# A top-two mixture of experts in units of three, three and two half sets instead of four, two and two, with the low parts, tables and gates of VectorE moved

## The chip, the cores and the metric

The program runs on one core of one Trainium2 chip. The metric is the device time of one execution in microseconds. Before the change three executions took 279.44, 279.63 and 281.62 us (median 279.63 us).

## The reference

`x` is 16 images of 32 channels and 32 x 32 pixels, in float32. Two layers are added to it, one after the other.

- **First layer.** Each pixel's 32 channels are normalised. Patches of 2 x 2 pixels become 4096 tokens of 128 values. A router (128 x 8) gives each token its best two of 8 experts, and a softmax over these two gives two gates. Expert e computes `h = token @ w1[e]` (128 x 512), multiplies the first half of h by the sigmoid of the second, and multiplies that by `w2[e]` (256 x 128). The two outputs, weighted by the gates, are added to the token.
- **Second layer.** Each pixel is normalised again. In every image each of 16 experts takes its 8 best pixels, pools them, runs a small network with a GELU on the pooled vector, and adds the result back to those pixels.

All products are wanted in float32 accuracy, so the kernel splits each operand into a high and a low part.

## The kernel before, in words

The images come in four **sets** of four images. Each set has two **half sets** and eight **token tiles** of 128 tokens, so there are 8 half sets of four tiles and 32 tiles. SyncE (SP) issues most DMAs, GpSimd (POOL) the indirect ones, and each engine works through its own instructions in the order written.

**The front.** For each half set TensorE multiplies the pixels by a matrix that centres them and gives router logits (`mix`, L1081) and transposes the patches (`patches`, L1090). ScalarE squares and takes roots. VectorE reduces, divides and writes the normalised tokens `xn` (`half`, L759; its first instruction is the variance L740). After every two half sets `top_two` (L780 to L792) picks two experts per token, TensorE counts with a row of small matmuls how many tokens of each expert come earlier (`place_slots`, L1093), and `slots_of` (L797, L801) turns this into a row number in DRAM for every token and choice. `send` (L470) then scatters each tile of `xn` twice, once for each choice, into the DRAM tensor `slot_x` with one indirect DMA each (L476): 64 sends, in order, on POOL.

**Units.** In `slot_x` the rows are sorted by expert within a **unit**, and padded with zeros to tiles of 128 rows (`pad`, on SP's queue, L352, after `pads_ready`). Before the change `UNIT_SETS = ((0, 1), (2,), (3,))`: unit 0 holds sets 0 and 1, units 1 and 2 one set each. That gives 39, 23 and 23 expert tiles, so 43 pairs of tiles with one to spare. `tile_table` (L804 to L826) works out on VectorE which expert and which rows each tile has; `back_rows` (L829) where each token finds its outputs.

**The weights.** ScalarE writes the high parts of w1 (in four pieces) and of w2 (in one) between its work on half sets. VectorE writes the low parts after everything else of the front: four instructions of 128 x 1024 for w1 (L868) and one of 128 x 2048 for w2 (L871), both with two inputs in SBUF. Then it makes `gate_bd` (L905).

**The steps.** In a loop of 43 pairs, SP loads two tiles of `slot_x` (L376, up to 8 tiles ahead), TensorE transposes them (`rows`, L1167), multiplies by w1 in three products (`up`, L1174 to L1176), transposes the gated product (`mid`, L1184) and multiplies by w2 (`down`, L1195 and L1197). ScalarE takes the sigmoid and high parts, VectorE the gated product (L884), the low parts (L879, L889) and the sum (L899). SP stores each tile 14 tiles later (LAG). TensorE enters the loop with

```python
            pe.wait_ge(lo_ready, 5)
            pe.wait_ge(gate_bd_ready, 1)
```

and SP's first load of a unit with

```python
                        sp.wait_ge(table_ready, u + 1)
                        sp.wait_ge(x_sent[u], 16 * TOPK * SET_TILES * len(UNIT_SETS[u]))
                        sp.wait_ge(pads_stored[u], 16 * (EXP1 + 1))
```

so the loop begins when all sends of unit 0 have landed. SP's queue is in order: all pads of all units are issued ahead of the first load, and a load that waits holds up the stores behind it.

**After the steps.** POOL gathers each token's two outputs (`gather_back`, L490: 64 indirect DMAs in order of half sets, a unit at a time once its last tile is stored), ScalarE multiplies by the gates, VectorE adds, and the second layer follows, first bound by VectorE and then by TensorE.

Of the kernel before, what the change touches and what calls it, by code (L numbers as in the profile page):

```python
# [7 lines left out]
Q = PATCH * PATCH  # L8
# [14 lines left out]
UNIT_SETS = ((0, 1), (2,), (3,))  # L23
UNITS = len(UNIT_SETS)
UNIT_OF = tuple(u for s in range(SETS) for u in range(UNITS) if s in UNIT_SETS[u])
# [13 lines left out]
GBUF, OBUF, LAG = 8, 6, 14  # L39


def metaformer_moe_kernel(nc, x, router_w, w1, w2, gate_w, gate_b, weight1, weight2, out):
# [15 lines left out]
    with ctx:  # L58
# [3 lines left out]
        def sem(name):  # L62
# [56 lines left out]
                                  for i in range(3))  # L119
        hot_slots = room2[:, 3 * NTE:3 * NTE + TOPK * SET_TILES * EXP1].rearrange("p (k t e) -> p k t e", k=TOPK,  # L120
                                                                                e=EXP1)
        tile_cmp, tile_gap = (room2[0:1, i * NTE:i * NTE + max(UNIT_TILES) * EXP1].rearrange("p (t e) -> p t e", e=EXP1)
                              for i in (4, 6))
# [91 lines left out]
        def half_tiles(buf, n):  # L215

            s, j = n // 2, n % 2
            return buf[:, s * SET_TILES:(s + 1) * SET_TILES, :].rearrange("p (b j) d -> p j b d", j=2)[:, j]
# [31 lines left out]
        slot_bank = bank[:, 7, 0:SET_TILES * EXP1].rearrange("p (t e) -> p t e", e=EXP1)  # L250

        def count_bank(u):

            return bank[:, 7, (SET_TILES + u) * EXP1:(SET_TILES + u + 1) * EXP1]
# [9 lines left out]
        def set_tiles(ap, s):  # L264

            return ap[:, s * SET_TILES:(s + 1) * SET_TILES]
# [36 lines left out]
        def by_expert(ap):  # L303

            return ap.unsqueeze(1).to_broadcast([P, SET_TILES, EXP1])
# [7 lines left out]
        def _(sp):  # L313
# [91 lines left out]
        def _(pool):  # L405
# [64 lines left out]
            def send(s):  # L470

                pool.wait_ge(half_ready, 2 * (s + 1))
                pool.wait_ge(slots_ready, s + 1)
                for t in range(s * SET_TILES, (s + 1) * SET_TILES):
                    for k in range(TOPK):
                        nc.gpsimd.indirect_dma_start(  # L476
                            slot_x[:, :], bass.IndirectOffsetOnAxis(ap=slot_i[:, k, t:t + 1], axis=0), xn[:, t, :],
                            None).then_inc(x_sent[UNIT_OF[s]], 16)

# [6 lines left out]
            def gather_back(i):  # L486

                n, b, k = i // (SET_IMG * TOPK), i // TOPK % SET_IMG, i % TOPK
                t = n // 2 * SET_TILES + 2 * b + n % 2
                nc.gpsimd.indirect_dma_start(  # L490
                    back[:, t, k, :], None, slot_rows[UNIT_OF[n // 2]][:, :],
                    bass.IndirectOffsetOnAxis(ap=back_i[:, k, t:t + 1], axis=0)).then_inc(back_loaded[n][b // 2], 16)

            for s in range(SETS):
                send(s)
            for s in range(SETS):
                if s == UNIT_SETS[UNIT_OF[s]][0]:
                    unit_stored(UNIT_OF[s])
                for i in range(s * 2 * SET_IMG * TOPK, (s + 1) * 2 * SET_IMG * TOPK):
                    gather_back(i)  # L500
# [3 lines left out]
        def _(act):  # L504
# [89 lines left out]
            def by_gate(n, i):  # L594

                act.wait_ge(back_loaded[n][i], 16 * 2 * TOPK)
                for b in (2 * i, 2 * i + 1):
                    t = n // 2 * SET_TILES + 2 * b + n % 2
# [117 lines left out]
        def _(dve):  # L716
# [55 lines left out]
            def pick(s, k):  # L772

                link(nc.vector.tensor_reduce(col[:, k, s * SET_TILES:(s + 1) * SET_TILES], set_tiles(ranks, s), AX.X,
                                             ALU.max))
                return nc.vector.tensor_tensor(
                    set_tiles(hot[:, k], s), by_expert(rank8[:, :]),
                    spread(col[:, k, s * SET_TILES:(s + 1) * SET_TILES], EXP1), ALU.is_equal)

            def top_two(s):  # L780

                top, second = (col[:, i, s * SET_TILES:(s + 1) * SET_TILES] for i in (6, 2))
                own, rank = set_tiles(shifted, s), set_tiles(ranks, s)
                link(nc.vector.tensor_reduce(top, set_tiles(logits, s), AX.X, ALU.max))
                link(nc.vector.tensor_tensor(own, set_tiles(logits, s), spread(top, EXP1), ALU.subtract))
                link(nc.vector.scalar_tensor_tensor(rank, own, 0.0, by_expert(rank8[:, :]), ALU.is_equal, ALU.mult))
                link(pick(s, 0))
                link(nc.vector.scalar_tensor_tensor(own, set_tiles(hot[:, 0], s), LOWEST, own, ALU.mult, ALU.add))
                link(nc.vector.tensor_reduce(second, own, AX.X, ALU.max))
                link(nc.vector.tensor_tensor(rank, own, spread(second, EXP1), ALU.is_equal))  # L790
                link(nc.vector.tensor_tensor(rank, rank, by_expert(rank8[:, :]), ALU.mult))
                pick(s, 1).then_inc(hot_ready, 1)  # L792

            def slots_of(s):

                dve.wait_ge(slots_psum, s + 1)
                link(nc.vector.tensor_tensor(  # L797
                    hot_slots[:, :, :, :], hot[:, :, s * SET_TILES:(s + 1) * SET_TILES, :],
                    slot_bank.unsqueeze(1).to_broadcast([P, TOPK, SET_TILES, EXP1]), ALU.mult))
                with nc.allow_low_precision(reason="one term of each sum is a slot number below 2^24, the others are 0"):  # L800
                    nc.vector.reduce_sum(slot_i[:, :, s * SET_TILES:(s + 1) * SET_TILES], hot_slots[:, :, :, :], AX.X  # L801
                                         ).then_inc(slots_ready, 1)

            def tile_table(u):  # L804

                count, a = count_bank(u), UNIT_START[u]
                b = UNIT_START[u + 1] if u + 1 < UNITS else TABLE
                span = slice(a, b)
                nc.vector.tensor_scalar(need_i[:, 0, u], count, float(P - 1), None, ALU.add).then_inc(dve_step, 1)
                steps[0] += 1  # L810
                nc.vector.tensor_tensor(pad_row[:, u], count[0:1], region_row[0:1, u], ALU.add).then_inc(pads_ready, 1)
                dve.wait_ge(dve_step, steps[0])
                link(nc.vector.tensor_scalar(need_i[:, 1, u], need_i[:, 0, u], 7, None, ALU.logical_shift_right))
                link(nc.vector.tensor_copy(tiles_of[:, u], need_i[:, 1, u]))
# [14 lines left out]
            def back_rows(u):  # L829

                a, b = UNIT_SETS[u][0] * SET_TILES, (UNIT_SETS[u][-1] + 1) * SET_TILES
# [16 lines left out]
            for s in range(SETS):  # L848
# [12 lines left out]
            link(nc.vector.tensor_scalar(col[:, 4, :], col[:, 3, :], 1.0, None, ALU.add))  # L861
            link(nc.vector.reciprocal(gates[:, 0, :], col[:, 4, :]))
            nc.vector.tensor_tensor(gates[:, 1, :], col[:, 3, :], gates[:, 0, :], ALU.mult)

# [47 lines left out]
            for p in range(n + 2):  # L912
                if p + 1 < n:
                    part_x(p + 1)
# [482 lines left out]
```

## Time and profile before

| | |
|---|---|
| median of three executions | 279.63 us |
| the profiled execution | 280.29 us, of which its span is 278.6 us |
| busy share of the span: PE, DVE, ACT, POOL | 73%, 67%, 52%, 50% |
| chain that ended last, by engine | PE 59%, DVE 17%, POOL 13%, issue 6%, DMA 3%, ACT 2% |
| mean granted TensorE clock | 0.871 of full speed |

PE is TensorE, PEld its weight loads, DVE VectorE, ACT ScalarE, POOL GpSimd and SPq the DMA queue that SyncE issues to. All times are microseconds from the start of the span. A busy share is a mean over three very different stages: the front (to 70.7), the loop (to 204.0) and the rest.

### The profile page before, as it was taken

The page shows a single profiled execution, that of the slowest core. Times are in us where ns is not written, and L with a number is a line of the kernel's source. Part 1 is how long each engine was busy: PE and PEld are TensorE (multiplying, and loading weights), DVE is VectorE, ACT ScalarE, POOL GpSimd, SP SyncE. Part 2 cuts the span into 40 slices and gives each one's busy share as a digit, 9 for nine tenths or more (in the row PEclk, how much of TensorE's full clock was granted, in tenths as well). Part 3 has the DMA queues.
Part 4 walks back from the last instruction along what each step waited for, and adds up shares of the span by engine and source line. Part 5 has one row for each costly group of instructions (what it writes and reads, how often), then busy time and mean ns, then how long its engine had stood idle before and what let it go on. Part 6 is the DMA issues. An engine that isn't in the chain of part 4 may idle for free.

```text
span 278.6 us, 4777 instructions
## 1 busy us (share of the span) xinstructions
PE 204.0 (73%) x1378; PEld 169.8 (61%) x1378; DVE 187.7 (67%) x433; ACT 143.6 (52%) x320; POOL 139.6 (50%) x180
## 2 busy tenths in 40 slices
PE   2966332000799999999999999999812652999995
PEld 2856222000589889889898898898712221756861
DVE  1698997950269756757667667667569989967442
ACT  4534463200246556556566565565567879465501
POOL 7817777887777772000057777777617760000000
PEclk9999755555599999999999999999995696699999
DMA  7996953301524444333345455543311120000404
GB/s 236 251 221 153 278 170 118 104 28 60 156 86 138 147 145 122 86 86 86 95 117 149 133 147 142 149 135 107 105 46 48 51 55 1 0 1 2 151 0 151
DMA packets 42005, 31.03 MB, mean 111 GB/s; under 512 B 8044, under 2 KB 36732, under 8 KB 41980
## 3 DMA queue, kind: packets, MB, share of 16 engines
q1 hardware_dynamic: 37752, 22.32, 29.1%
q0 software_dynamic: 4096, 8.40, 10.4%
q8 instruction: 12, 0.20, 0.3%
q14 instruction: 13, 0.11, 0.1%
q10 hardware_dynamic: 132, 0.02, 0.0%
HBM read 15.63 MB, written 15.07 MB: 110 GB/s over the span
## 4 chain that ended last, share of the span: by engine, by line
PE 59%; DVE 17%; POOL 13%; issue 6%; DMA 3%; ACT 2%; SPq 0%; DVEq 0%; POOLq 0%
POOL slot_x L476 13%; PE bank L1195 10%; PE bank L1174 8%; PE bank L1175 7%; PE bank L1176 7%; PE bank L1184 6%; PE bank L1167 4%; PE bank L1197 4%; PE bank L1328 3%; PE bank L1259 2%; DVE gsum L951 2%; DVE xn L952 2%; DVE xn L965 2%; DVE xa L939 2%; PE bank L1081 1%
## 5 line engine op out<-in xcount | busy, mean ns | idle before, releaser
L490 POOL DMA_INDIRECT room<-slot_rows,back_i x64 | 61.3, 958 | 60.2 <-DMA slot_rows<-room 41.3
L476 POOL DMA_INDIRECT slot_x<-xn,slot_i x64 | 67.0, 1047 | 25.2 <-issue 19.2
L884 DVE TENSOR_TENSOR room<-bank,room 128x512 f32<-128x512 f32 x43 | 29.7, 691 | 41.4 <-ACT room L570 41.4
L570 ACT ACTIVATE room<-bank 128x512 f32<-128x512 f32 x43 | 25.7, 597 | 44.8 <-PE bank L1176 43.9
L1195 PE MATMUL bank<-w_parts,hs_hi 128*128 x172 | 45.2, 340 | 1.6 <-DVE room L899 1.6
L1174 PE MATMUL bank<-w_hi,xs_hi 128*128 x86 | 38.8, 452 | 0.0
L1197 PE MATMUL bank<-w_parts,hs_lo 128*128 x172 | 38.5, 224 | 0.0
L1167 PE MATMUL bank<-ident,room 128*128 128x128 f32 x86 | 18.3, 294 | 23.4 <-DMA room<-slot_x 22.4
L1175 PE MATMUL bank<-w_lo,xs_hi 128*128 x86 | 35.0, 408 | 0.0
L1176 PE MATMUL bank<-w_hi,xs_lo 128*128 x86 | 34.9, 405 | 0.0
L1195 PEld LDWEIGHTS bank<-w_parts,hs_hi 128*128 128x128 f32 x172 | 32.6, 189 | 1.9 <-issue 1.9
L1197 PEld LDWEIGHTS bank<-w_parts,hs_lo 128*128 128x128 f32 x172 | 33.1, 192 | 0.0
L889 DVE TENSOR_TENSOR hs_lo<-bank,hs_hi 128x512 fp32r<-128x512 f32 x43 | 29.3, 681 | 0.4 <-ACT hs_hi L574 0.4
L566 ACT CAST xs_hi<-bank 128x256 fp32r<-128x256 f32 x43 | 16.3, 380 | 20.8 <-PE bank L1167 20.8
L879 DVE TENSOR_TENSOR xs_lo<-bank,xs_hi 128x256 fp32r<-128x256 f32 x43 | 17.9, 417 | 13.3 <-ACT xs_hi L566 13.3
L1184 PE MATMUL bank<-ident,room 128*128 128x128 f32 x172 | 25.8, 273 | 0.1
L574 ACT CAST hs_hi<-bank 128x512 fp32r<-128x512 f32 x43 | 25.0, 582 | 0.4 <-PE bank L1184 0.4
L1184 PEld LDWEIGHTS bank<-ident,room 128*128 128x128 f32 x172 | 21.4, 140 | 6.2 <-DVE room L884 0.3
L1167 PEld LDWEIGHTS bank<-ident,room 128*128 128x128 f32 x86 | 9.2, 145 | 24.3 <-DMA room<-slot_x 22.8
L579 ACT COPY cross<-bank 128x256 f32<-128x256 f32 x43 | 16.0, 372 | 12.3 <-PE bank L1197 12.3
L899 DVE TENSOR_TENSOR room<-bank,cross 128x256 f32<-128x256 f32 x43 | 17.9, 417 | 2.4 <-ACT cross L579 2.4
L1176 PEld LDWEIGHTS bank<-w_hi,xs_lo 128*128 128x128 f32 x86 | 16.8, 195 | 4.2
(179 smaller groups left out, 365.7 us busy)
## 6 DMA issues: line engine op xcount, KB each, us to landing
room<-slot_x SPq DMA_DIRECT2D x86, 64.0 KB, 1.9
slot_rows<-room SPq DMA_DIRECT2D x86, 64.0 KB
room<-in_L_conv_w_dram SPq DMA_DIRECT2D x4, 512.0 KB, 12.3
out_dram<-room SPq DMA_DIRECT2D x8, 256.0 KB, 2.0
xa<-in_x_dram SPq DMA_DIRECT2D x3, 512.0 KB, 7.2
slot_x<-zeros SPq DMA_DIRECT2D x3, 512.0 KB
slot_x<-zeros SPq DMA_DIRECT2D x24, 64.0 KB
slot_x<-xn,slot_i POOLq DMA_INDIRECT x64, 2.4
```

What stands on the lines that cost most here:

```text
L476: nc.gpsimd.indirect_dma_start(slot_x[:, :], bass.IndirectOffsetOnAxis(ap=slot_i[:, k, t:t + 1], axis=0), xn[:, t, :], None).then_inc(x_se ...
L490: nc.gpsimd.indirect_dma_start(back[:, t, k, :], None, slot_rows[UNIT_OF[n // 2]][:, :], bass.IndirectOffsetOnAxis(ap=back_i[:, k, t:t + 1 ...
L570: nc.scalar.activation(sig[:, p % 2], up_banks(p)[:, :, HID:UP], ACT.Sigmoid).then_inc(sig_ready, 1)
L884: nc.vector.tensor_tensor(glu[:, p % 2], up_banks(p)[:, :, 0:HID], sig[:, p % 2], ALU.mult).then_inc(glu_ready, 1)
L889: nc.vector.tensor_tensor(hs_lo[:, p % 2].rearrange("p a n -> p (a n)"), bank[:, 5 + p % 2, :], hs_hi[:, p % 2].rearrange("p a n -> p (a n ...
L1167: last = nc.tensor.transpose(bank[:, 0, a * P:(a + 1) * P], rows_in[:, t % GBUF, :], ident[:, :])
L1174: mm(o, x_hi, w1_hi[:, bass.ds(offs[a], UP)], start=True, stop=False)
L1175: mm(o, x_hi, w1_lo[:, bass.ds(offs[a], UP)], start=False, stop=False)
L1176: last = mm(o, x_lo, w1_hi[:, bass.ds(offs[a], UP)], start=False, stop=True)
L1184: last = nc.tensor.transpose(bank[:, 5 + p % 2, i * P:(i + 1) * P], glu[:, p % 2, a, k * P:(k + 1) * P], ident[:, :])
L1195: mm(down_bank[:, a], h_hi, w2_flat[:, bass.ds(offs[a] + k * 2 * D, 2 * D)], start=(k == 0), stop=False)
L1197: last = mm(down_bank[:, a, 0:D], h_lo, w2_flat[:, bass.ds(offs[a] + k * 2 * D, D)], start=False, stop=(k == 1))
```

## The change

Units become runs of half sets, and a new level, the **batch**, is what `top_two`, `place_slots`, `slots_of` and `send` work on: half sets 0 and 1; 2; 3 to 5; 6 and 7. Unit 0 is batches 0 and 1, unit 1 batch 2, unit 2 batch 3. The tiles of a half set lie side by side now. `tile_table` is split into `unit_counts` (four instructions up to `tiles_of`, with the pads) and the table proper (from the scan L815 on). The low parts are cut into 8 and 4 pieces, and TensorE gets 24 dummy transposes of `ident` (`WARM`).

```diff
-UNIT_SETS = ((0, 1), (2,), (3,))
+HALF_TILES = SET_TILES // 2
+UNIT_HALVES = ((0, 3), (3, 6), (6, 8))
+BATCH_HALVES = ((0, 2), (2, 3), (3, 6), (6, 8))
...
-UNIT_TILES = tuple(TOPK * SET_TILES * len(sets) + EXP1 - 1 for sets in UNIT_SETS)
+UNIT_TILES = tuple(TOPK * HALF_TILES * (b - a) + EXP1 - 1 for a, b in UNIT_HALVES)
...
+WARM = 24
...
-                        sp.wait_ge(x_sent[u], 16 * TOPK * SET_TILES * len(UNIT_SETS[u]))
+                        sp.wait_ge(x_sent[u], 16 * TOPK * (unit_tiles(u)[1] - unit_tiles(u)[0]))
...
-            def send(s):
+            def send(i):
-                pool.wait_ge(half_ready, 2 * (s + 1))
-                pool.wait_ge(slots_ready, s + 1)
-                for t in range(s * SET_TILES, (s + 1) * SET_TILES):
+                pool.wait_ge(half_ready, BATCH_HALVES[i][1])
+                pool.wait_ge(slots_ready, i + 1)
+                for t in range(*batch_tiles(i)):
...
+            def unit_counts(u):
+                nc.vector.tensor_scalar(need_i[:, 0, u], count_bank, float(P - 1), None, ALU.add).then_inc(dve_step, 1)
                 steps[0] += 1
+                nc.vector.tensor_tensor(pad_row[:, u], count_bank[0:1], region_row[0:1, u], ALU.add
+                                        ).then_inc(pads_ready, 1)
...
+            def tile_table(u):
+                a, b = UNIT_START[u], UNIT_START[u + 1] if u + 1 < UNITS else TABLE
+                span = slice(a, b)
+                dve.wait_ge(dve_step, steps[0])
                 link(nc.vector.tensor_tensor_scan(end_of[:, u], one_chain[:, :], tiles_of[:, u], 0.0, ALU.mult, ALU.add))
...
-            for s in range(SETS):
-                if s + 1 < SETS:
-                    link(half(2 * s + 2))
-                slots_of(s)
-                if s == UNIT_SETS[UNIT_OF[s]][-1]:
-                    tile_table(UNIT_OF[s])
-                if s + 1 < SETS:
-                    link(half(2 * s + 3))
-                    top_two(s + 1)
-            ins = nc.vector.tensor_scalar(col[:, 5, :], col[:, 2, :], 0.0, None, ALU.add)
-            ins.then_inc(second_ready, 1)
-            dve.wait_ge(exp_ready, 1)
-            ... (three instructions that make the gates)
-            for i in range(4):
-                w = slice(i * EXP1 * UP // 4, (i + 1) * EXP1 * UP // 4)
-                dve.wait_ge(hi_ready, i + 1)
+            link(half(2))
+            slots_of(0)
+            top_two(1)
+            link(half(3))
+            slots_of(1)
+            unit_counts(0)
+            link(half(4))
+            tile_table(0)
+            link(half(5))
+            top_two(2)
+            link(half(6))
+            slots_of(2)
+            unit_counts(1)
+            link(half(7))
+            top_two(3)
+            nc.vector.tensor_scalar(col[:, 5, :], col[:, 2, :], 0.0, None, ALU.add).then_inc(second_ready, 1)
+            w_pieces = 8
+            for i in range(w_pieces):
+                w = slice(i * EXP1 * UP // w_pieces, (i + 1) * EXP1 * UP // w_pieces)
+                dve.wait_ge(hi_ready, i // 2 + 1)
                 nc.vector.tensor_tensor(w1_lo[:, w], w1_raw[:, w], w1_hi[:, w].bitcast(fp32),
                                         ALU.subtract).then_inc(lo_ready, 1)
+                if i == 1:
+                    slots_of(3)
+                    unit_counts(2)
             dve.wait_ge(hi_ready, 5)
-            (one instruction for the low part of w2)
+            for i in range(4):
+                w = slice(i * EXP1 // 2, (i + 1) * EXP1 // 2)
+                ... (the same on w2_parts[:, w] and w2_raw[:, w])
+            def make_gates():
+                dve.wait_ge(exp_ready, 1)
+                ... (the three instructions that make the gates)
...
             for p in range(n + 2):
                 if p + 1 < n:
                     part_x(p + 1)
+                if p in (1, 2):
+                    tile_table(p)
+                if p in (4, 5, 6):
+                    back_rows(p - 4)
+                if p == 7:
+                    make_gates()
                 if p < n:
                     gated(p)
                 if 1 <= p <= n:
                     part_h(p - 1)
                 if p >= 2:
                     finish_rows(p - 2)
-                if 2 <= p < 2 + UNITS:
-                    back_rows(p - 2)
...
-            for s in range(SETS):
-                ... (mix, place_slots and patches by sets)
+            mix(4)
+            place_slots(0)
+            patches(3)
+            mix(5)
+            place_slots(1)
+            patches(4)
+            mix(6)
+            patches(5)
+            mix(7)
+            place_slots(2)
+            patches(6)
+            patches(7)
+            place_slots(3)
...
-            pe.wait_ge(lo_ready, 5)
+            pe.wait_ge(lo_ready, 4)
+            for _ in range(WARM):
+                nc.tensor.transpose(bank[:, 1, 0:P], ident[:, :], ident[:, :])
+            pe.wait_ge(lo_ready, 12)
             pe.wait_ge(gate_bd_ready, 1)
```

The gathers and the adds of the last stage go by half sets in the same way; their number and order of half sets stay. The units have 31, 31 and 23 tiles, again 43 pairs.

## Rows read from the trace of the kernel before

**Rows 1.** The chain that ended last, at the loop: start, length, what.

```profile
68.17 0.37 SPq L376
68.73 1.96 DMA room<-slot_x
70.73 0.49 PE bank L1167
...
80.24 0.44 PE bank L1184 x4
...
195.42 0.44 PE bank L1184 x4
```

**Rows 2.** Timeline of POOL, sends: start, length, instruction, idle time before it.

```profile
20.62 1.19 POOL L476 DMA_INDIRECT slot_x<-xn,slot_i  x1 [5.96 <-DVE slot_i L801]
...
49.95 0.95 POOL L476 DMA_INDIRECT slot_x<-xn,slot_i  x1 [0.30 <-issue]
51.21 1.78 POOL L476 DMA_INDIRECT slot_x<-xn,slot_i  x1 [0.30 <-issue]
...
55.56 4.48 POOL L476 DMA_INDIRECT slot_x<-xn,slot_i  x1 [0.30 <-issue]
...
65.39 0.96 POOL L476 DMA_INDIRECT slot_x<-xn,slot_i  x1 [0.31 <-issue]
```

**Rows 3.** Timeline of DVE in the front.

```profile
14.27 0.22 DVE L784 TENSOR_REDUCE col<-room 128x8 f32<-128x64 f32 x1
...
16.99 0.68 DVE L740 TENSOR_REDUCE gvar<-square 128x16 f32<-128x512 f32 x1
...
19.07 0.29 DVE L797 TENSOR_TENSOR room<-hot,bank 128x128 f32<-128x128 bf16 x1
...
19.59 0.68 DVE L740 TENSOR_REDUCE gvar<-square 128x16 f32<-128x512 f32 x1
...
27.13 0.16 DVE L809 TENSOR_SCALAR need_i<-bank 128x8 int32<-128x8 f32 x1
...
27.74 0.18 DVE L815 TENSOR_TENSOR_SCAN end_of<-one_chain,tiles_of 128x8 f32<-128x8 f32 x1
...
30.47 0.67 DVE L740 TENSOR_REDUCE gvar<-square 128x16 f32<-128x512 f32 x1
...
50.94 4.62 DVE L868 TENSOR_TENSOR w_lo<-room,w_hi 128x1024 fp32r<-128x1024 f32 x4
55.48 3.78 DVE L871 TENSOR_TENSOR w_parts<-room,w_parts 128x2048 fp32r<-128x2048 f32 x1
```

**Rows 4.** Timeline of SP in the front, the pads.

```profile
32.08 19.78 SPq L352 DMA_DIRECT2D slot_x<-zeros  x24
```

**Rows 5.** Timeline of POOL, gathers of the last stage.

```profile
199.92 0.94 POOL L490 DMA_INDIRECT room<-slot_rows,back_i  x1 [0.30 <-issue]
207.71 0.94 POOL L490 DMA_INDIRECT room<-slot_rows,back_i  x1 [6.85 <-DMA slot_rows<-room]
...
216.93 1.14 POOL L490 DMA_INDIRECT room<-slot_rows,back_i  x1 [0.30 <-issue]
```

**Rows 6.** Timeline of DVE in the last stage.

```profile
216.56 0.69 DVE L952 SCALAR_TENSOR_TENSOR xn<-gsum,xa 128x512 f32<-128x512 f32 x1
```

**Rows 7.** Stretches: length, busy per engine, granted clock, DMA share, GB/s.

```profile
72.00:77.00 5.00, 4.88 (x14) 3.90 (x15) 1.46 (x4) 1.23 (x3) 3.78 (x5) 0.50 0.47 144
77.00:78.00 1.00, 1.00 (x4) 0.73 (x3) 0.06 (x1) 0.00 (x0) 0.71 (x1) 0.57 0.52 156
100.00:200.00 100.00, 99.89 (x679) 88.89 (x677) 65.93 (x136) 58.12 (x135) 49.74 (x54) 1.00 0.44 120
204.10:207.00 2.90, 0.00 (x0) 0.00 (x0) 2.52 (x9) 2.88 (x10) 0.00 (x0) 1.00 0.22 60
207.00:208.00 1.00, 0.00 (x0) 0.00 (x0) 0.93 (x3) 1.00 (x1) 0.29 (x1) 0.78 0.00 0
```

**Rows 8.** Groups by line, the dummy transposes of the last stage.

```profile
L1276 PE MATMUL bank<-ident 128*128 128x128 f32 x24 | 3.5, 277 | 0.0
```

More of the change, by code:

```diff
@@ L488, in gather_back @@
                 n, b, k = i // (SET_IMG * TOPK), i // TOPK % SET_IMG, i % TOPK
-                t = n // 2 * SET_TILES + 2 * b + n % 2
+                t = n * HALF_TILES + b
                 nc.gpsimd.indirect_dma_start(
-                    back[:, t, k, :], None, slot_rows[UNIT_OF[n // 2]][:, :],
+                    back[:, t, k, :], None, slot_rows[UNIT_OF_HALF[n]][:, :],
                     bass.IndirectOffsetOnAxis(ap=back_i[:, k, t:t + 1], axis=0)).then_inc(back_loaded[n][b // 2], 16)
-            for s in range(SETS):
-                send(s)
-            for s in range(SETS):
-                if s == UNIT_SETS[UNIT_OF[s]][0]:
-                    unit_stored(UNIT_OF[s])
-                for i in range(s * 2 * SET_IMG * TOPK, (s + 1) * 2 * SET_IMG * TOPK):
+            for i in range(BATCHES):
+                send(i)
+            for u in range(UNITS):
+                unit_stored(u)
+                a, b = unit_tiles(u)
+                for i in range(a * TOPK, b * TOPK):
                     gather_back(i)
@@ L597, in by_gate @@
                 for b in (2 * i, 2 * i + 1):
-                    t = n // 2 * SET_TILES + 2 * b + n % 2
+                    t = n * HALF_TILES + b
                     for k in range(TOPK):
@@ L770, in half, with pick @@
                                             AX.X)
[L772 to L788, printed above, removed]
+            def pick(i, k):
+                (a, b), n = batch_tiles(i), batch_tiles(i)[1] - batch_tiles(i)[0]
+                link(nc.vector.tensor_reduce(col[:, k, a:b], ranks[:, a:b], AX.X, ALU.max))
+                return nc.vector.tensor_tensor(hot[:, k, a:b], by_expert(rank8[:, :], n),
+                                               spread(col[:, k, a:b], EXP1), ALU.is_equal)
@@ new lines, in top_two @@
+            def top_two(i):
+                (a, b), n = batch_tiles(i), batch_tiles(i)[1] - batch_tiles(i)[0]
+                top, second, own, rank = col[:, 6, a:b], col[:, 2, a:b], shifted[:, a:b], ranks[:, a:b]
+                link(nc.vector.tensor_reduce(top, logits[:, a:b], AX.X, ALU.max))
+                link(nc.vector.tensor_tensor(own, logits[:, a:b], spread(top, EXP1), ALU.subtract))
+                link(nc.vector.scalar_tensor_tensor(rank, own, 0.0, by_expert(rank8[:, :], n), ALU.is_equal, ALU.mult))
+                link(pick(i, 0))
+                link(nc.vector.scalar_tensor_tensor(own, hot[:, 0, a:b], LOWEST, own, ALU.mult, ALU.add))
@@ L789, in top_two @@
                 link(nc.vector.tensor_reduce(second, own, AX.X, ALU.max))
                 link(nc.vector.tensor_tensor(rank, own, spread(second, EXP1), ALU.is_equal))
[L791 to L796, printed above, removed]
+                link(nc.vector.tensor_tensor(rank, rank, by_expert(rank8[:, :], n), ALU.mult))
+                pick(i, 1).then_inc(hot_ready, 1)
@@ L800, in slots_of @@
                 with nc.allow_low_precision(reason="one term of each sum is a slot number below 2^24, the others are 0"):
[L801 to L809, printed above, removed]
+                    nc.vector.reduce_sum(slot_i[:, :, a:b], hot_slots[:, :, 0:n, :], AX.X).then_inc(slots_ready, 1)
@@ L877, in part_x @@
+            def make_gates():
+                dve.wait_ge(exp_ready, 1)
+                link(nc.vector.tensor_scalar(col[:, 4, :], col[:, 3, :], 1.0, None, ALU.add))
+                link(nc.vector.reciprocal(gates[:, 0, :], col[:, 4, :]))
+                nc.vector.tensor_tensor(gates[:, 1, :], col[:, 3, :], gates[:, 0, :], ALU.mult)
             def part_x(p):
```

107 lines of the change are left out of this document (49 added, 58 removed).

## The prediction

> **What bounds the kernel now.** I read the chain of waits first, since it names what sets the end. Until 70.7 us it is a row of sends on POOL, then the landing of the first tile; from there to 204 it is TensorE [rows 1]. Mids follow each other at (195.42 - 80.24)/39 = 2.953 us per step, and TensorE is busy 99.89 of 100 us in the loop [rows 1, 7]: both kernels have 43 pairs, so 43 steps at that price. What remains is when the loop starts, how its first steps run, and what follows it.
>
> The second view is POOL's timeline [rows 2]. The reader should see a row of scatters, 1.26 us from start to start (49.95 to 51.21), nothing but issue between them. Unit 0 has 32. The 24th starts at 49.95; the 32nd, eight later, at 65.39 and not at 49.95 + 8 x 1.263 = 60.05: 5.34 us are lost. The sends at 51.21 and 55.56 took 1.78 and 4.48 us instead of 0.95.
>
> The third view, VectorE's timeline, shows why [rows 3]. Its low parts, two SBUF inputs each, run from 50.94 to 55.5 in four instructions of 1.135 us pitch and from 55.48 to 59.26 in one. The send of 55.56 ends at 60.04, 0.95 before which is 59.09, just ahead of the end of that instruction. The send of 51.21 gets through at 52.99 - 0.95 = 52.04, the end of the first of the four, although the next follows at once. So a send that starts inside such an instruction waits for its end, and then gets in. The last stage shows it at the size of the new pieces: the gather of 216.93 takes 1.14 instead of 0.94 us beside a 128x512 instruction that runs from 216.56 to 217.25 [rows 5, 6].
>
> The Trainium skill, "SBUF — State Buffer", section "Who interferes with whom", says that a VectorE instruction with two SBUF inputs contends with GpSimd's SBUF reads and that the loser blocks for the whole instruction, but also that a `tensor_tensor` was not seen to stall a DMA. By the second half the sends would lose nothing (the third rival's 266.1); by the first they lose what I add below. The rows agree with the first: 4.48 us.
>
> **The change, part by part.**
>
> *Fewer sends ahead of the loop: 10.1 us.* Unit 0 waits for 24 sends instead of 32: 8 x 1.263 = 10.1. They start at 20.62 as before, since half set 2 and the first `slots_of` keep their place.
>
> *Low parts in pieces: 2.9 us.* When do they run? VectorE's order is the old one up to 19.59 [rows 3]. Prices: a half set 19.07 - 16.99 = 2.08 (the last, without a variance, 1.5); top two over 8 tiles 16.99 - 14.27 = 2.72; eleven instructions of 32 values more or fewer at 1.135/1024 us a value make it 3.1 at 12 tiles and 2.3 at 4; slots 0.52, counts 27.74 - 27.13 = 0.61, table 30.47 - 27.74 = 2.73 at 39 tiles, by its four wide instructions 2.45 at 31 and 2.3 at 26. Four half sets 8.3, one of 1.5, tops 2.3 + 3.1 + 2.7, two slots and counts 2.3, one table 2.45: 22.7, with 0.2 of waiting for TensorE's counts the pieces begin at 42.5. Eight at 0.6 and four at 3.78/4 = 0.95, with slots and counts (1.1) after the second, end at 52.2; `gate_bd` 0.4 more. So sends 18 to 24 lie beside them. I lay them over the pieces, each waiting for the end of the piece in which it starts: 0.57, 0, 0.41, 0.54, 0.28, 0.69, 0: 2.5 us. The bounds are 0 and 6 us (rivals below); 2.5 is nearest to what the gather at 216.93 shows, 0.2 in 0.69. The 24th send starts at 49.95 + 2.5 = 52.4 instead of 65.39: the loop starts **13.0 us** earlier. From the last send's start to the first load it is 68.17 - 65.39 = 2.78, to the first transpose 70.73 - 65.39 = 5.34, now at 57.8.
>
> *What else could be late.* VectorE's end, 59.3 before and 52.6 now, is 5 us ahead of 57.8; if the sends were free it would be the next bound. SP issues all pads ahead of its first load, and the last eight wait for the counts of unit 2, now at 44.5; at 19.78/24 = 0.82 each they are out by 51.1, ahead of 55.2 [rows 4]. TensorE's counting for batch 2 is wider (12 tiles) and is the 0.2 above. The split gates and counts add no instruction.
>
> *Tables in the steps: +1.3 us.* In the loop VectorE is busy 65.93% [rows 7], so 1.0 us of each step is free. Tables of 2.45 and 2.3 now stand ahead of the gated product in steps 1 and 2; behind them in VectorE's queue wait that product, the low part of the last one and the sum, and TensorE waits for all three. At half clock step 1 has room (VectorE busy 1.46 of 5.0 us at 72 to 77 [rows 7]), so the first table hides; of the second, 2.3 - 1.0 = 1.3 us stands out. Nothing to 2.75 (both, less two free microseconds) are the bounds. Back rows and gates, in steps 4 to 7, hide as the back rows did in steps 2 to 4. The tables of units 1 and 2 are first asked for at tile 28, some 40 us later.
>
> *The dummy transposes: 0.* Before, TensorE began the loop at half clock, 0.50 from 72 on, and rose at 77.86 (0.57 over 77 to 78) [rows 7]: 5.9 us of work that would take 2.9 at full clock. The 24 transposes start when four pieces are done, 46.0, and take 3.5 us at full clock [rows 8], at most 7 at half: they end at 49.5 to 53. TensorE is then idle to 57.8, 4.8 us or more. After the loop TensorE stopped before 204.1 and the clock fell at 207.8 [rows 7], 3.7 us later. So the loop most likely starts at 1.2 GHz again. By "TensorE: Matmul & The Clock Gate" (Part 4) of the Trainium skill, transposes don't count as TensorE activity, so that the clock would not rise at all; no row here tests that alone, and the sum is the same.
>
> *Units of 31, 31 and 23 tiles: 0.* The gathers of unit 1 are 24 instead of 16, at 1.25 us 30 us. Its last tile is 12 pairs, 35.4 us, ahead of unit 2's, whose gathers begin at 207.71, so POOL is idle 5.4 us in between instead of 6.85 [rows 5]. The rest follows the end of the loop as before.
>
> **Sum.** The profiled execution took 280.29 us (span 278.6 and 1.7 around it). -13.0 + 1.3 = -11.7 gives 268.6. The median stands 0.66 below the profiled one; I take half of that: **268.3 us**. Its own range, with the send delays from 1 to 4 us and the tables from 0.5 to 2, is 266 to 270.5.
>
> **Rivals.**
> 1. *The clock holds.* If the transposes end late or the sends early, the loop starts at full clock. Then 2.9 us are won, but VectorE has no room in step 1, and both tables stand out (2.75): 280.29 - 13.0 - 0.15 = 267.1. Against it stands the idle time of 4.8 us.
> 2. *The pieces shut POOL out.* If back-to-back pieces leave no gap, the send caught at 44.8 waits to 52.2, and the 24th starts at 58.5, 6.9 earlier than before: 280.29 - 6.9 + 1.3 = 274.7. Against it: the send of 51.21 got in between two pieces.
> 3. *The pieces cost nothing.* As the 0.22 us instructions of the front delay no send [rows 2, 3], pieces of 0.6 might not either: the 24th send at 49.95, -15.4 + 1.3 gives 266.1, with a held clock 264.7. Against it: the gather of 216.93.
> 4. *Slower.* SP's first load of unit 1, tile 31, waits for sends 25 to 48, with stores and further loads queued behind it. They start at 53.7 and at 1.263 each let the load go at 85.5; TensorE wants the tile in pair 15, at 57.8 + 15 x 2.95 = 102. Only beyond 16.5 us of delay does it stall, and to eat the 11.7 as well the sends must come 28 us late, 2.4 us each. Then 281 or more, 283 at 2.5 us each. For it: one send took 4.48. Against it: VectorE's loop products read PSUM, and POOL's 49.74 busy us of 100 there hold only sends and gathers of ordinary length.
>
> **How the numbers follow.** Forecast 0.57, rival 1 0.20, rival 2 0.08, rival 3 0.11, rival 4 0.04. The range, 264.5 to 271.5, takes in the forecast's own and rivals 1 and 3, and leaves out rivals 2 and 4 and some of the edges. About 1% (2.8 us) is what a measurement of this kernel can tell from no change. Faster than that are the forecast and rivals 1 to 3, 0.95 with a little off for a rival 2 that runs longer; slower 0.03; within it 0.02.
>
> **What would show it.** In the trace after: the 24th send starts near 52.4, and sends 18 to 24 take 0.95 to 1.65 us in the steps of the pieces; the first load goes out 2.8 us later, and VectorE's low parts end 2 us or more ahead of that; the granted clock is 0.50 in the first step; mids are 2.95 apart from step 5 on, with one or two longer gaps before. A first transpose later than 60, a loop that waits for tile 31, or a last stage that is not 74.5 us after the loop's end would prove a step wrong.

## The result and the profile after

The changed kernel took 267.49 us (median of four, 266.04 to 270.29); the kernel before, run beside it, 280.62. The ratio is 0.9516 with a 95% interval of 0.9443 to 0.9589. The profiled execution took 266.04 us; its span is 264.3 us, against 278.6 before.

The chain of waits at the loop's entry (start, length, what):

```profile
50.00 2.29 DMA slot_x<-xn,slot_i
52.84 1.76 DMA room<-slot_x
...
54.95 0.54 PE bank L1200 x2
```

The first load is issued at 52.84 instead of 68.17 [rows 1]: 15.3 us earlier, where 13.0 was forecast. POOL's timeline (start, length, instruction, idle time before it) shows the 24th send, the one at 50.00, and what happened around it:

```profile
43.45 0.96 POOL L484 DMA_INDIRECT slot_x<-xn,slot_i  x1 [0.31 <-issue]
44.72 1.19 POOL L484 DMA_INDIRECT slot_x<-xn,slot_i  x1 [0.30 <-issue]
46.21 0.96 POOL L484 DMA_INDIRECT slot_x<-xn,slot_i  x1 [0.30 <-issue]
47.47 0.96 POOL L484 DMA_INDIRECT slot_x<-xn,slot_i  x1 [0.30 <-issue]
48.73 0.96 POOL L484 DMA_INDIRECT slot_x<-xn,slot_i  x1 [0.30 <-issue]
50.00 0.96 POOL L484 DMA_INDIRECT slot_x<-xn,slot_i  x1 [0.30 <-issue]
51.26 1.58 POOL L484 DMA_INDIRECT slot_x<-xn,slot_i  x1 [0.30 <-issue]
53.14 1.65 POOL L484 DMA_INDIRECT slot_x<-xn,slot_i  x1 [0.30 <-issue]
```

Of the sends of unit 0 only the one at 44.72 lost anything, 0.23 us; the two that lost 0.6 and 0.7 belong to unit 1. VectorE's timeline in the same stretch:

```profile
39.48 0.25 DVE L756 RECIPROCAL rstd<-std 128x16 f32<-128x16 f32 x1 [1.22 <-ACT std L545]
...
43.78 1.29 DVE L880 TENSOR_TENSOR w_lo<-room,w_hi 128x512 fp32r<-128x512 f32 x2
...
46.18 3.87 DVE L880 TENSOR_TENSOR w_lo<-room,w_hi 128x512 fp32r<-128x512 f32 x6
49.98 4.03 DVE L888 TENSOR_TENSOR w_parts<-room,w_parts 128x512 fp32r<-128x512 f32 x4
53.94 0.33 DVE L929 TENSOR_TENSOR gate_bd<-bank,own 128x64 f32<-128x64 f32 x2
```

Six pieces take 49.98 - 46.18 = 3.80 us, 0.633 each; two of them are 1.267, and one send follows another by 1.263. Three sends start 0.01 to 0.02 us after a piece does (the middle piece at 47.45), and the fourth as the w2 pieces begin. The first and the last of these three pieces, seen one at a time:

```profile
46.18 0.74 DVE L880 TENSOR_TENSOR w_lo<-room,w_hi 128x512 fp32r<-128x512 f32 x1
...
48.72 0.74 DVE L880 TENSOR_TENSOR w_lo<-room,w_hi 128x512 fp32r<-128x512 f32 x1
```

The three pieces beside which a send starts take 0.74 us, the shortest of the eight 0.678: here the piece gives way, by 0.06 us, and the send goes ahead. The reader should compare 46.21 with 46.18 and 48.73 with 48.72. The stretch is part of the step: a piece with no send beside it lets the next start after 0.602 us, one with a send after 0.668, together 1.27; two undisturbed pieces would take 1.20.

At the other end of VectorE's work there is little room left: `gate_bd` is done at 54.3, TensorE starts at 54.95. Then come the first steps. TensorE's timeline, transposes of the gated product (mids):

```profile
61.27 0.60 PE L1217 MATMUL bank<-ident,room 128*128 128x128 f32 x4
...
64.25 0.66 PE L1217 MATMUL bank<-ident,room 128*128 128x128 f32 x4 [0.76 <-DVE room L908]
...
68.06 0.66 PE L1217 MATMUL bank<-ident,room 128*128 128x128 f32 x4 [0.39 <-DVE room L908]
...
71.82 0.60 PE L1217 MATMUL bank<-ident,room 128*128 128x128 f32 x4
...
74.77 0.60 PE L1217 MATMUL bank<-ident,room 128*128 128x128 f32 x4
```

They are 2.98, 3.81 and 3.76 us apart, and 2.95 only from the fourth on; in the kernel before no two were more than 3.0 apart after the first. From the first load to the fifth mid it is 74.77 - 52.84 = 21.93 us, before 89.01 - 68.17 = 20.84 (the fifth mid in TensorE's timeline of the kernel before):

```profile
89.01 0.60 PE L1184 MATMUL bank<-ident,room 128*128 128x128 f32 x4
```

So of the 15.3 us 1.1 is given back, and 14.2 remain. After the loop, from VectorE's first add to the end, it is 73.8 us in both. The span is 14.3 shorter.

I use three marks of each profile from here on: the **first load** issued, the **fifth mid**, and the end.

| kernel | first load | fifth mid | between | span | ratio to before (95%) |
|---|---|---|---|---|---|
| before | 68.17 | 89.01 | 20.84 | 278.6 | |
| changed | 52.84 | 74.77 | 21.93 | 264.3 | 0.9516 (0.9443 to 0.9589) |
| e1_no_warm | 52.79 | 75.32 | 22.53 | 264.8 | 0.9502 (0.9442 to 0.9561) |
| e2_tables_later | 53.27 | 73.17 | 19.90 | 263.0 | 0.9432 (0.9373 to 0.9490) |
| e3_warm_40 | 53.01 | 74.59 | 21.58 | 265.7 | 0.9488 (0.9425 to 0.9551) |
| e4_later_warm_40 | 53.30 | 72.71 | 19.41 | 262.2 | 0.9365 (0.9306 to 0.9425) |
| e5_big_pieces | 57.26 | 80.02 | 22.76 | 269.6 | 0.9619 (0.9574 to 0.9664) |
| e6_six_pieces | 55.52 | 78.11 | 22.59 | 269.0 | 0.9598 (0.9545 to 0.9650) |
| e7_units_only | 53.07 | 79.14 | 26.07 | 268.7 | 0.9624 (0.9571 to 0.9677) |
| e8_rest_only | 63.99 | 86.16 | 22.17 | | 0.9876 (0.9837 to 0.9915) |
| e9_no_gap | 53.13 | 72.76 | 19.63 | 264.5 | 0.9483 (0.9410 to 0.9557) |
| e10_later_no_warm | 53.14 | 72.83 | 19.69 | | 0.9456 (0.9412 to 0.9500) |
| e11_spread_no_gap | 53.17 | 71.12 | 17.95 | 262.0 | 0.9343 (0.9279 to 0.9406) |
| e12_spread_no_warm | 54.02 | 74.05 | 20.03 | 264.0 | 0.9457 (0.9407 to 0.9507) |

The span is left out for e8 and e10, whose profiled executions were slow ones with a low clock in the last stage, which the ratios leave out. The last stage also took 75.2 instead of 73.8 us in the profiles of e3, e6, e9 and e11, so that a difference of about 1.4 us between spans says nothing on the edit; the marks do.

### The profile page after: what moved, and what is told of

The parts are those of the page before. It is cut to its first block, busy times and chain, and to the rows that moved or that the text cites. A ratio compares the mean times of both kernels' runs of the same rounds, so it can differ in the third digit from the quotient of the medians.

```text
span 264.3 us, 4833 instructions
## 1 busy us (share of the span) xinstructions
PE 209.8 (79%) x1402; PEld 174.5 (66%) x1402; DVE 188.3 (71%) x440; ACT 143.9 (54%) x320; POOL 136.2 (52%) x180
## 4 chain that ended last, share of the span: by engine, by line
PE 59%; DVE 27%; issue 4%; POOL 4%; ACT 3%; DMA 2%; DVEq 0%; SPq 0%; POOLq 0%
PE bank L1228 10%; PE bank L1207 7%; PE bank L1209 7%; PE bank L1208 7%; PE bank L1217 6%; PE bank L1200 4%; PE bank L1230 4%; PE bank L1361 3%; POOL slot_x L484 3%; PE bank L1292 2%; DVE xn L979 2%; DVE gsum L978 2%; DVE xn L992 2%; DVE xa L966 2%; PE bank L1108 1%
## 5 line engine op out<-in xcount | busy, mean ns | idle before, releaser
L484 POOL DMA_INDIRECT slot_x<-xn,slot_i x64 | 63.3, 988 | 23.3 <-issue 18.9
L1217 PE MATMUL bank<-ident,room 128*128 128x128 f32 x172 | 25.9, 273 | 1.3 <-DVE room L908 1.2
L1217 PEld LDWEIGHTS bank<-ident,room 128*128 128x128 f32 x172 | 21.2, 140 | 7.8 <-DVE room L908 2.3
L1200 PE MATMUL bank<-ident,room 128*128 128x128 f32 x86 | 17.6, 285 | 2.9 <-DMA room<-slot_x 2.0
L903 DVE TENSOR_TENSOR xs_lo<-bank,xs_hi 128x256 fp32r<-128x256 f32 x43 | 17.8, 415 | 2.6 <-ACT xs_hi L574 2.6
L1208 PEld LDWEIGHTS bank<-w_lo,xs_hi 128*128 128x128 f32 x86 | 16.8, 195 | 2.0
```

What stands on the lines that cost most here:

```text
L484: nc.gpsimd.indirect_dma_start(slot_x[:, :], bass.IndirectOffsetOnAxis(ap=slot_i[:, k, t:t + 1], axis=0), xn[:, t, :], None).then_inc(x_se ...
L1200: last = nc.tensor.transpose(bank[:, 0, a * P:(a + 1) * P], rows_in[:, t % GBUF, :], ident[:, :])
L1208: mm(o, x_hi, w1_lo[:, bass.ds(offs[a], UP)], start=False, stop=False)
L1217: last = nc.tensor.transpose(bank[:, 5 + p % 2, i * P:(i + 1) * P], glu[:, p % 2, a, k * P:(k + 1) * P], ident[:, :])
```

## The experiments

**The units alone.** e7 keeps the new units and puts everything else of VectorE's order back: tables of all units, gates, then uncut low parts ahead of the loop, no dummies.

```diff
             unit_counts(1)
+            tile_table(1)
 ...
+            slots_of(3); unit_counts(2); tile_table(2); (gates); (four pieces for w1, one for w2)
```

> Only the new units and batches: tables of all units ahead of the loop, gates there too, low parts uncut after them as in the kernel before, back rows in steps 2 to 4, no dummy transposes. By the prices of the rows VectorE then ends its low parts and gate matrix at about 59.7, later than the first tile lands (55 to 59), so VectorE is what the loop waits for: first transposes near 59.8, 10.4 us ahead of the kernel before, time 269 to 270.5. Rival B (the eight sends alone carry the gain, VectorE's end does not bind): first transposes at 55 to 56.5, time 265 to 267.

Theory A holds. The first load goes out at 53.07, but TensorE then waits for VectorE until 60.5 (VectorE's timeline, then TensorE's):

```profile
55.81 3.77 DVE L890 TENSOR_TENSOR w_parts<-room,w_parts 128x2048 fp32r<-128x2048 f32 x1
```

```profile
60.52 0.66 PE L1197 MATMUL bank<-ident,room 128*128 128x128 f32 x2 [12.14 <-DVE w_parts L890]
```

The first transposes come 9.7 us earlier than before (60.52 against 70.2). The time was 271.13, a little over the range; the kernel before, run beside it, took 281.73, 1.1 us more than beside the changed kernel. So of the 15.1 us by which the first load comes earlier 9.7 reach TensorE; then VectorE's end at 59.9 binds.

**All but the units.** e8 goes back to four, two and two half sets; on VectorE half sets 3 and 4 and on TensorE `place_slots(1)` move with the batches.

```diff
-UNIT_HALVES = ((0, 3), (3, 6), (6, 8))
-BATCH_HALVES = ((0, 2), (2, 3), (3, 6), (6, 8))
+UNIT_HALVES = ((0, 4), (4, 6), (6, 8))
+BATCH_HALVES = ((0, 2), (2, 4), (4, 6), (6, 8))
```

> All of the change but the units: unit 0 has half sets 0 to 3 (32 sends) again, units 1 and 2 two each. Theory A (the loop waits for the last send of unit 0): the 32nd send starts at 60.1 to 61.5 instead of 65.39 in the kernel before, the first transposes run 4 to 5 us earlier than before, the tables take 1.0 to 1.5 us back, time 275.5 to 277. Rival B (the low parts were the bound before, so that their move alone brings most): 270 or less.

The 32nd send starts at 61.21 and the first transposes run 4.4 us earlier than before (65.79 against 70.2), as theory A has it, and the first steps gave back 1.3 us, which its range had counted. The time of 278.81 is still some 2 us above that range; about 1 us of this is the kernel before, which took 281.73 beside it, and the rest is open. The ratio, 0.9876, is clear of 1 but a change of little more than 1%. Units alone take 3.8% off, the rest alone 1.2%, both 4.8%: about the sum. With the units alone VectorE binds (60.5), with the rest alone the sends (63.99); only both together let the loop begin at 55.

**The size of the pieces.** e5 leaves the low parts uncut in their new place, e6 cuts w1 in six.

```diff
-            w_pieces = 8
+            w_pieces = 4        (e5; and one instruction for w2)
+            w_pieces = 6        (e6; 683 columns, the last 681)
```

> The changed kernel with its low parts uncut: four instructions of 128x1024 (slots and counts of batch 3 after the first) and one of 128x2048. Theory A (a send that starts inside an instruction with two SBUF inputs waits for its end): sends 20 to 24 lose 2 to 5 us together instead of 0.23, one of them takes 2 us or more beside the 128x2048 instruction, the first load goes out at 54.5 to 58 instead of 52.84, the time is 2 to 5 us longer than that of the changed kernel. Rival B (the pieces did nothing, only fewer sends lie there now): sends of 0.95 to 1.3 us, first load within 0.7 us, same time.

> The changed kernel with the low part of w1 in six pieces of 683 columns (681 the last) instead of eight of 512, so that two pieces no longer take as long as one send to the next (1.26 us). Theory A (in the changed kernel the sends fell in step with the pieces: two pieces of 0.63 us are one send's 1.263, and each send came just as a piece began and went ahead of it): out of step, the sends beside the six pieces lose 0.2 to 0.5 us each, 0.6 to 1.6 us up to the 24th instead of 0.23, and the first load goes out that much later. Rival B (a piece of under 0.9 us holds up no send, whatever the phase): 0.3 us or less.

In e5 two sends take 1.96 and 3.44 us, those of unit 0 lose 3.7 together, and the first load goes out at 57.26 (1.1 of it because this execution began its sends at 21.51 instead of 20.42). In e6 (POOL's timeline, then VectorE's) not one of five gets through free:

```profile
45.08 1.58 POOL L484 DMA_INDIRECT slot_x<-xn,slot_i  x1 [0.30 <-issue]
46.97 1.48 POOL L484 DMA_INDIRECT slot_x<-xn,slot_i  x1 [0.30 <-issue]
48.75 1.25 POOL L484 DMA_INDIRECT slot_x<-xn,slot_i  x1 [0.30 <-issue]
50.31 1.42 POOL L484 DMA_INDIRECT slot_x<-xn,slot_i  x1 [0.30 <-issue]
52.04 1.68 POOL L484 DMA_INDIRECT slot_x<-xn,slot_i  x1 [0.30 <-issue]
```

```profile
46.75 3.20 DVE L881 TENSOR_TENSOR w_lo<-room,w_hi 128x683 fp32r<-128x683 f32 x4
49.87 4.02 DVE L889 TENSOR_TENSOR w_parts<-room,w_parts 128x512 fp32r<-128x512 f32 x4
```

They lose 2.6 us together, more than theory A's 1.6: the last two, 1.2 of it, fall beside the w2 pieces, which I had left out. The piece is 0.78 us here (49.87 - 46.75, by four), and 1.263 is no multiple of it. The first load is 2.7 us later than in the changed kernel (0.4 of it from the start of the sends), the time about 3 us longer. So what matters is not only the size of a piece: eight pieces fall in step with the sends, six don't. This is no chance of one execution: in all nine profiles with these pieces and units (the changed kernel, e1 to e4, e9 to e12) the 20th send takes 1.19 to 1.23 us and the next four 0.95 to 0.96. The 20th waits for the end of the second piece (45.07); behind that piece VectorE does the slots and counts for 1.1 us and starts the third at 46.18, just as POOL comes to the 21st at 46.21. From there a send meets the start of every second piece. That the slots and counts take nearly as long as one send to the next is part of this; no run takes them away.

**The tables.** e2 moves them within the steps.

```diff
-                if p in (1, 2):
-                    tile_table(p)
-                if p in (4, 5, 6):
-                    back_rows(p - 4)
+                if p == 0:
+                    tile_table(1)
+                if p in (8, 9, 10, 11):
+                    tile_table(2, range(2 * (p - 8), 2 * (p - 7)))
+                if p in (4, 5, 12):
+                    back_rows({4: 0, 5: 1, 12: 2}[p])
```

> The changed kernel with table 1 moved into step 0, ahead of the first gated product, and table 2 spread over steps 8 to 11, two instructions in each; back rows of unit 2 in step 12. Theory A (the tables held up TensorE by 2.4 us, not by the 1.3 of the forecast): no gap between mids longer than 3.1 us from pair 2 on, the fifth group of mids begins near 72.4 instead of 74.77, and the time falls by 2.0 to 2.6 us, to about 264.5. Rival B (the early steps are late for another reason, loads or the clock): less than 0.7 us.

The fifth mid comes 19.90 us after the first load instead of 21.93, and no two mids are more than 3.0 apart. Theory A holds, at 2.0 us instead of its 2.4; without dummies on both sides (e1 against e10) it is 22.53 - 19.69 = 2.8. The time fell by 2.5 us, to 265.03, as theory A has it.

**The dummy transposes.** e1 takes them out, e3 has 40, e4 is e2 with 40, e10 is e2 with none.

```diff
-WARM = 24
+WARM = 0            (e1, e10)
+WARM = 40           (e3, e4)
```

> The changed kernel without the dummy transposes (WARM = 0). Theory A (the two tables in steps 1 and 2 eat what the clock gives): the granted clock stays at 0.50 from the first transposes of the loop (about 55.0) to about 62.4 instead of 60.05, but the fifth group of mid transposes still begins within 0.3 us of the 74.77 of the changed kernel, and the time stays at 266 to 267.5 us. Rival B (the earlier rise is won time): the fifth group begins 1.0 to 1.3 us later and the time is 1 us or more longer.

> The changed kernel with 40 dummy transposes instead of 24, so that they reach to the landing of the first tile (about 54.9). Theory A (the clock rises at about 53.3 as before and then holds, since TensorE is no longer idle): 1.00 from 53.3 on through the first step, the fifth group of mids at 73.4, 1.35 us earlier, the time about 1.3 us shorter. Rival B (it falls at 56.9 all the same): mids and time as in the changed kernel.

> Both: tables as in the kernel with the moved tables, 40 dummy transposes. Theory A: the two add up but for the room that table 1 loses in step 0 at full clock: the fifth group of mids at 71.4 to 71.9, some 3 us before the 74.77 of the changed kernel, time about 263.5. Rival B (only one of the two counts): as the better of the two kernels with one change.

> The kernel with the moved tables and no dummy transposes: with the tables out of the way the clock's rise is all that differs from 24 or 40 of them. Theory A (the tables hid the clock's worth): it rises about 5.3 us after the first transposes; the fifth group of mids 17.8 to 18.5 us after the first transposes against 17.2 with 40; time 264.5 to 266. Rival B (dummies are worth nothing with the tables moved either): mids and time as with 40.

What the clock did in the changed kernel (stretch and its length, busy time of PE, PEld, DVE, ACT, POOL, granted clock, DMA share, GB/s):

```profile
48.00:53.00 5.00, 4.97 (x24) 4.57 (x22) 5.00 (x8) 0.00 (x0) 3.93 (x4) 0.50 0.49 145
53.00:54.00 1.00, 0.00 (x0) 0.00 (x0) 1.00 (x3) 0.00 (x0) 0.86 (x1) 0.86 0.27 83
...
56.00:57.00 1.00, 0.60 (x3) 0.61 (x4) 0.34 (x1) 0.12 (x1) 0.69 (x2) 0.85 0.50 148
57.00:60.00 3.00, 3.00 (x9) 2.34 (x9) 0.42 (x1) 0.77 (x3) 2.25 (x3) 0.50 0.51 150
60.00:61.00 1.00, 1.00 (x5) 0.76 (x5) 0.89 (x2) 0.34 (x2) 0.84 (x1) 0.95 0.63 194
```

A granted clock of 0.50 is 1.2 GHz, 1.00 is 2.4 GHz, and a value between them is a mean over a stretch in which it changed: 0.85 over 56 to 57 says that it fell at 56.7. It rose to 2.4 GHz at 53.28, when the transposes had just ended (52.97), stood high while TensorE was idle, and fell at 56.7, 0.1 us into the first product; at 60.1 it rose again, during the loop's own work. In e1 it rose at 60.6, and not at 62.4. So the dummies bought 0.5 us of clock in the products and 0.55 us at the fifth mid, between the two theories and nearer to A; the times, 266.98 in e1 and 267.49 in the changed kernel, do not show it. The first rise came 5.7 us after the start of these 24 dummies, but 3.0 us after the start of the same 24 in e2, so that a few tenths from one profile each say little. With 40, which end at 53.81, e3's theory A fell: the clock went down at 57.6, among products that filled TensorE:

```profile
57.00:58.00 1.00, 1.00 (x6) 0.82 (x5) 0.41 (x1) 0.37 (x1) 0.69 (x2) 0.80 0.58 183
58.00:61.00 3.00, 3.00 (x9) 2.32 (x9) 1.11 (x4) 0.86 (x2) 2.39 (x3) 0.50 0.56 175
```

In e4, whose dummies ended at 54.16, it fell at 58.02; in e2, whose ended at 52.31, already at 54.44. In e4 the fifth mid came at 72.71, not at 71.4 to 71.9. Its time, 263.48, is nevertheless as forecast, 1.55 below e2's, of which the profiles show 0.8; the rest is open. e10 against e4 gives 0.3 us between the marks: its fifth mid comes 17.47 us after the first transposes, between the two theories (17.8 or more, and 17.2 as in e4) and nearer to rival B. So with gaps around the first loads the dummies are worth less than 1 us between the marks: -0.2 (e2 against e10), 0.3 (e4 against e10), 0.6 (the changed kernel against e1) and 0.95 (e3 against e1). The time of e10, 266.04, lies 2.6 above that of e4, which these marks do not explain; why is open.

**No gap.** e9 is e4 with 50 dummies and 8 more behind the first tile's transposes. e11 and e12 spread both tables, with and without these dummies.

```diff
             rows(0)
+            for _ in range(8):
+                nc.tensor.transpose(bank[:, 1, 0:P], ident[:, :], ident[:, :])
 ...                                                      (e11, e12)
+                if p in (3, 4, 5, 6):
+                    tile_table(1, range(2 * (p - 3), 2 * (p - 2)))
+                if p in (10, 11, 12, 13):
+                    tile_table(2, range(2 * (p - 10), 2 * (p - 9)))
```

> The kernel with the moved tables, 50 dummy transposes and 8 more after the first tile's transposes, so that TensorE is never idle for more than about 0.5 us from 48 on. Theory A (in the kernels with 24 and 40 the clock fell 3.9 us after the dummies ended because of the gaps around the first loads): it holds at 1.00 from its rise through the first steps, the fifth group of mids comes 16.4 us after the first transposes instead of 17.2 with 40, the time is 0.7 to 1.3 us below that kernel's 263.5. Rival B (it falls within the first steps whatever fills the gap): 17.2 or later and 263 to 264.

> The kernel without a gap in the dummy transposes (clock 1.00 from its rise on), but with both tables spread, two instructions to a step: table 1 in steps 3 to 6, back rows in 7, 8 and 14, gates in 9, table 2 in 10 to 13. Theory A (with table 1 whole in step 0 VectorE took the place of the clock, 0.94 us of waiting for the first gated product): no such wait, the fifth group of mids 17.7 to 18.4 us after the first load is issued, against 19.63 with the table in step 0 and 19.69 without dummies; time 261.8 to 263.5 where the last stage takes no longer than in the changed kernel. Rival B (the first steps are bound by the landing of tiles or by ScalarE): 19 us or more.

> The same spread tables and no dummy transposes at all. Theory A (what the clock at the loop's start is worth shows only where no table stands in the first steps): clock 0.50 to about 60.4, the fifth group of mids 19.4 to 19.9 us after the first load, 1.5 us or more behind the kernel without a gap; time 263.3 to 265.3. Rival B (the clock is worth nothing there): within 0.5 us of the kernel without a gap.

In e9 the clock held from its rise on, yet nothing was won against e4, for two reasons. It rose only at 53.5 (51.2 in e4), so the 50 dummies filled TensorE up to 56.10, and the first transposes came 2.97 us after the first load instead of 2.20. Then TensorE waited for the gated product behind table 1 in step 0:

```profile
47.86 8.40 PE L1201 MATMUL bank<-ident 128*128 128x128 f32 x50 [0.94 <-DVE w_lo L890]
56.10 0.38 PE L1212 MATMUL bank<-ident,room 128*128 128x128 f32 x2
...
61.80 0.65 PE L1229 MATMUL bank<-ident,room 128*128 128x128 f32 x4 [0.94 <-DVE room L918]
```

The clock is theory A's; the fifth mid comes 16.66 us after the first transposes, between A's 16.4 and B's 17.2, and the time, 265.98, is above the ranges of both: the table and the late end of the dummies were missing in my steps. With the tables spread (e11; stretches, then mids):

```profile
53.00:55.00 2.00, 2.00 (x19) 1.80 (x17) 1.73 (x4) 0.00 (x0) 1.70 (x2) 1.00 0.30 88
55.00:57.00 2.00, 1.58 (x12) 1.21 (x12) 0.42 (x1) 0.37 (x1) 1.39 (x3) 1.00 0.46 140
57.00:60.00 3.00, 3.00 (x16) 2.42 (x16) 1.02 (x2) 1.24 (x3) 2.39 (x3) 1.00 0.56 173
```

```profile
60.20 0.61 PE L1231 MATMUL bank<-ident,room 128*128 128x128 f32 x4
...
62.27 0.60 PE L1231 MATMUL bank<-ident,room 128*128 128x128 f32 x4
```

The first two mids are 2.07 apart and the fifth comes 17.95 us after the first load, 4.0 sooner than in the changed kernel and 1.7 sooner than in e9. Of these 1.7 us 0.94 are the wait that is gone; 0.7 are the first transposes, which came 2.24 us after the first load, as the clock rose at 50.9 and the 50 dummies were through at 55.04. Without dummies, e12, it is 20.03: 2.1 us for the clock, which the forecast had priced at 2.9 [rows 7]; in e12 it rose 8.1 us after the first load, in e1 and e10 7.8 and 7.3, so the price is that of these two executions. The times are 263.77 and 265.69 (the latter with a front 0.8 us later), both a little above their ranges. The intervals of e11 (ratio 0.9343) and e4 (0.9365) lie below that of the changed kernel: both beat it, by 1.5 to 2%, and the kernel before.

## Why the prediction was right

The time came out 0.8 us below the forecast, well inside the range, and the end that was forecast moved for the reason given: the loop waits for unit 0's last send. That it came so near is in part luck: the profiled executions fell by 14.3 us where the sum had 11.7, and 266.04 is what rival 3 had (266.1), with its 24th send at 49.95; only the median of all executions lies near 268.3. Step by step:

- **Eight sends fewer, 10.1 us: right.** The 24th starts at 50.00, as in the kernel before (49.95), and the first load follows by 2.84, forecast 2.78.
- **The delays beside the pieces, 2.5 us: mis-sized, 0.23.** This is the step that failed. That a send waits for the end of a running instruction is what the rows said and what e5 and e6 show again. But I let every send wait that starts after a piece, however little. Two of my waits, 0.57 and 0.54 in pieces of 0.6, belong to sends that start 0.03 and 0.06 us into one; in the runs a send that starts 0.01 to 0.03 us in goes ahead, and the piece is stretched, so that two pieces take as long as one send to the next and the following sends meet a start again. e6, out of step, loses 2.6, the size I had. The missing 2.3 us are most of the 2.6 by which the profiled execution beat the sum (268.6 against 266.04). Rival 3 was right on the outcome with a wrong reason: pieces of this size do hold up sends that start later in them.
- **VectorE 5 us ahead of the loop: wrong, 0.7.** Its work ended at 54.3 instead of 52.6, because it waited 1.22 us for a root (L756 above): ScalarE's root of the last half set stands behind a copy of patches and a high part of w1, and the patches behind the wider `place_slots` on TensorE; and pieces were 0.03 to 0.04 us longer each. The low parts ended 1.2 us behind the first load, where I had wanted to see them 2 us ahead of it. With the loop 2.8 us earlier than forecast, little of the cover was left. It decided nothing.
- **The tables, +1.3: too small; 2.0 by e2, 2.8 without dummies.** The second is the upper bound I had named, both tables standing out. The room that I saw at half clock lay ahead of the first gated product, and table 1 was queued behind it.
- **The dummies, 0: nearly right as a sum, but not by the idle time given.** The clock was low again for the first products, as forecast. But TensorE was idle for 2.0 us ahead of the loop and not for 4.8, as the transposes ended late (52.97) and the sends early. That is the condition of rival 1, and yet the clock did not hold: it fell at 56.7, 0.1 us into the first product. (The fall after the loop, from which I judged this, was at 207.56 by the 0.78 of rows 7, and not at 207.8.) What the sum left out is the 0.55 us of e1. A sentence that I set beside it, that transposes don't count for the clock (the Trainium skill, "TensorE: Matmul & The Clock Gate", Part 4), is not borne out by these transposes: with nothing else on TensorE for 5.4 us the clock rose at 53.28, and in e11 it rose among them at 50.9 and held.
- **The sum of the first steps, +1.3: measured +1.1.** This is luck between two errors: the tables cost more, and the clock's last rise came 7.3 us after the first load, and 7.8 without any dummies (e1), against 9.7 before.
- **Units of 31, 31 and 23: right.** TensorE did not wait for tile 31, and the last stage took as long as before. The idle time between the gathers of units 1 and 2 was 1.67, not 5.4.

## What to carry to other kernels

When a queue of short issues runs beside another engine's long instructions that shut it out, what counts is where the issues start: cut the instructions so that a whole number of them fills the interval from issue to issue, and check in the timeline that the starts coincide. Here two pieces of 0.633 us did, and pieces of 0.78 cost 2.6 us. A piece of work that is moved "into the steps" of a loop should go in small portions, and into steps that have run in: the first steps have no work to hide it. Dummy work for the clock paid here (2.1 us, e11 against e12) where it reached to the first real instruction with a gap of no more than 0.4 us and no other engine was next in line; with gaps of 1 to 3 us it was worth less than 1 us, and 50 dummies that ran on longer, in e9, put the first transposes off by 0.7 us.

## What the runs showed of the hardware

- A clock that dummies had raised fell again among the loop's own products in e3 (at 57.6) and e4 (at 58.0), although these had filled TensorE for up to 0.9 us by then; it held in e9 and e11, where TensorE was idle for at most 0.4 us between the first dummy and the first product.
- A VectorE instruction with two SBUF inputs that starts together with a send on POOL (0.01 to 0.03 us ahead of it) is stretched by 0.06 us (0.74 against 0.68), and the send loses nothing; a send that starts 0.08 us or more into it waits to its end (e5, e6).
- The last stage, whose code is the same in the changed kernel and in e9, took 73.8 and 75.2 us, and the clock tells which: over six microseconds from about 229.4 on it was 1.00 in the changed kernel and 0.72 in e9:

```profile
229.30:235.30 6.00, 5.62 (x30) 3.54 (x30) 4.00 (x13) 4.32 (x7) 0.00 (x0) 1.00 0.01 1
```

```profile
229.50:235.50 6.00, 6.00 (x26) 4.52 (x26) 3.58 (x10) 4.04 (x7) 0.00 (x0) 0.72 0.02 4
```

What made the clock dip there in some executions was not tried.
